# A long convolution and a Haar wavelet layer: the place of the bfloat16 row transform in TensorE's order, and the layout of the coefficients

### What does this kernel compute?

```python
def _L0_conv_ref(x, z, Xw1, ..., bias, L):
    ...
    hx = _implicit_filter(z, Xw1, Xb1, Xw2, Xb2, Xw3, Xb3, Xwo, Xfreq, t, deltas)
    hy = _implicit_filter(z, Yw1, Yb1, Yw2, Yb2, Yw3, Yb3, Ywo, Yfreq, t, deltas)
    k = jnp.einsum('ijk,imk->ijmk', hx, hy)[0]
    k = jnp.transpose(k, (2, 0, 1))
    fft_size = 2 * L
    k_f = jnp.fft.rfft2(k, s=(fft_size, fft_size)) / fft_size
    u_f = jnp.fft.rfft2(x.astype(jnp.float32), s=(fft_size, fft_size))
    y = jnp.fft.irfft2(u_f * k_f, s=(fft_size, fft_size))[..., :L, :L]
    out = y + x * bias[:, None, None]
    return out.astype(x.dtype)

def _L1_conv_ref(x, v, conv_w, tau):
    ...
    f1 = haar2d(x)
    acc = jnp.zeros_like(f1[:, :conv_w.shape[1]])
    for i in range(v.shape[0]):
        f3 = f1 * v[i]
        f4 = jnp.einsum('bchw,oc->bohw', f3, conv_w[i])
        f5 = jnp.sign(f4) * jax.nn.relu(jnp.abs(f4) - tau[i])
        acc = acc + f5
    y = haar2d(acc, inverse=True)
    return y + x

x = _L0_conv_ref(x, ...)      # x: (4, 64, 256, 256) float32
x = _L1_conv_ref(x, ...)      # v, tau: (2, 1, 1, 256, 256), conv_w: (2, 64, 64)
```

### What was edited?

On TensorE `haar_rows` of unit step - 2 is called behind `mix_channels`, where it was called at the end of the same step. `coef` has the two rows of a pair side by side as its innermost axis, and the copies, the additions and `haar_cols`, which now takes its weights with a stride of two elements, follow; the tables are permuted to match. On ScalarE `turn` is called last in a step. On VectorE the coupling of the half sides is called behind scaling, `combine_edge` ahead of `take_done`, and the odd edge turns come one step later. In the last batch, tiles that the forward units no longer use serve as 14 more result slots, and the kept convolution is loaded up to 17 steps ahead.

```diff
 def cols_bank(v):
-    return B_ROWS if v >= N_UNITS - 2 * UNITS and v % 2 else B_COLS
+    return B_ROWS if v >= LAST and v % 2 else B_COLS
 
 def done_bank(v):
-    return B_CONV if v >= N_UNITS - 2 * UNITS and v % 2 else B_DONE
+    return B_CONV if v >= LAST and v % 2 else B_DONE
 
     return n if n and bank(n - 1) == bank(n) else n - 1
+
+
+def result_slots():
+
+    uses, place = [0] * (RING + SPARE), {}
+    for v in range(N_UNITS):
+        n = (v - LAST) % (RING + SPARE)
+        slot = v % RING if v < LAST else (LAST + n) % RING if n < RING else n
+        place[v] = slot, uses[slot]
+        uses[slot] += 1
+    return place, uses
+
+
+def lead(v):
+
+    return 4 if v < LAST else 4 + min(SPARE - 1, (v - LAST) // 2)
 
...
             load_at[last_item + 2] = (b, n)
-            turn_at[last_item + 2 if n % 2 else last_item + 3] = (b, n)
+            turn_at[last_item + 3] = (b, n)
     return load_at, turn_at
...
 
-        coef = sb("coef", [P, 2, NBLK, 2 * ITEMS, 2, CH])
+        coef = sb("coef", [P, 2, NBLK, 2 * ITEMS, CH, 2])
         rows_fwd = sb("rows_fwd", [P, P], bf16)
...
 
+        spare = ([img[:, k, :, :] for k in range(6)] + [tile[:, k, :, :] for tile in (toep_x, toep_y, conv) for k in range(2)] +
+                 [rows[:, k, :, :, :].rearrange("p c m i -> p c (m i)") for k in range(2)])
+        assert len(spare) == SPARE
+
+        def result(v):
+            slot = result_place[v][0]
+            return done[:, slot, :, :] if slot < RING else spare[slot - RING]
+
         block = ctx.enter_context(nc.Block())
...
             def load_resid(v):
+                slot, uses = result_place[v]
                 sp.wait_ge(kept[v % 2], 16 * (v // 2 + 1))
-                after(sp, stored[v % RING], 16 * (v // RING))
-                sp.dma_start(done[:, v % RING, :, :], conv_dram[v]).then_inc(resid_loaded[v % RING], 16)
+                after(sp, stored[slot], 16 * uses)
+                if slot >= RING and uses == 0:
+                    sp.wait_ge(coef_ready, N_UNITS)
+                    for k in range(2):
+                        sp.wait_ge(kept[k], 8 * N_UNITS)
+                sp.dma_start(result(v), conv_dram[v]).then_inc(resid_loaded[slot], 16)
 
                 after(sp, done_ready, v + 1)
-                sp.dma_start(out[v], done[:, v % RING, :, :]).then_inc(stored[v % RING], 16)
+                sp.dma_start(out[v], result(v)).then_inc(stored[result_place[v][0]], 16)
 
...
                     store(inv_at[step - 2])
-                if step + 4 in inv_at:
-                    load_resid(inv_at[step + 4])
+                for v in [inv_at[step + k] for k in range(4, 4 + SPARE) if step + k in inv_at]:
+                    if inv_at.get(step + lead(v)) == v:
+                        load_resid(v)
                 if step in edge_load_at:
                     return_edge(*edge_back_at[step])
-            for s in range(RING):
-                sp.wait_ge(stored[s], 16 * len(range(s, N_UNITS, RING)))
+            for s in range(RING + SPARE):
+                sp.wait_ge(stored[s], 16 * result_uses[s])
 
...
                     o = g * SIDE
-                    two_rows = [coef[:, h, m, 2 * q + g, :, :].rearrange("p a c -> p (a c)") for m in range(NBLK)]
-                    mm(ps[:, spec_bank(k), o:o + EDGE], two_rows[0], fwd[:, 0, :], start=True, stop=False, skip_group_check=True)
-                    last = mm(ps[:, spec_bank(k), o + SIDE - EDGE:o + SIDE], two_rows[1], fwd[:, 1, :],
+                    four = [coef[:, h, m, 2 * q:2 * q + 2, :, g].rearrange("p g c -> p (g c)") for m in range(NBLK)]
+                    mm(ps[:, spec_bank(k), o:o + EDGE], four[0], fwd[:, 0, :], start=True, stop=False, skip_group_check=True)
+                    last = mm(ps[:, spec_bank(k), o + SIDE - EDGE:o + SIDE], four[1], fwd[:, 1, :],
                               start=False, stop=True, skip_group_check=True)
...
                     mix_channels(item_at[step + 1])
+                if step - 2 in fwd_at:
+                    haar_rows(fwd_at[step - 2])
                 if step + 2 in item_at:
...
                     inv_cols(inv_at[step])
-                if step - 2 in fwd_at:
-                    haar_rows(fwd_at[step - 2])
 
...
                 after(act, turned_ready, u + 1 - 2 * UNITS)
-                nc.scalar.copy(coef[:, h, :, :, :, 2 * cp:2 * cp + 2].rearrange("p b g a c -> p (b g a) c"),
-                               ps[:, B_COEF, :].rearrange("p (c n) -> p n c", c=2)).then_inc(coef_ready, 1)
+                nc.scalar.copy(coef[:, h, :, :, 2 * cp:2 * cp + 2, :].rearrange("p b g c r -> p c (b g) r"),
+                               ps[:, B_COEF, :].rearrange("p (c n r) -> p c n r", c=2, r=2)).then_inc(coef_ready, 1)
 
...
                 after(act, cols_psum, v - 1)
-                nc.scalar.copy(turned[:, v % 2, :, :, :].rearrange("p c b n -> p (b n) c"),
-                               coef[:, h, :, :, :, 2 * cp:2 * cp + 2].rearrange("p b g a c -> p (b g a) c")).then_inc(turned_ready, 1)
+                nc.scalar.copy(turned[:, v % 2, :, :, :].rearrange("p c b (g r) -> p c (b g) r", r=2),
+                               coef[:, h, :, :, 2 * cp:2 * cp + 2, :].rearrange("p b g c r -> p c (b g) r")).then_inc(turned_ready, 1)
 
...
                     take_coef(fwd_at[step - 3])
-                if step + 1 in inv_at:
-                    turn(inv_at[step + 1])
                 if step in item_at:
...
                     split_mid(fwd_at[step - 1])
+                if step + 1 in inv_at:
+                    turn(inv_at[step + 1])
 
...
                 dve.wait_ge(done_psum, v + 1)
-                dve.wait_ge(resid_loaded[v % RING], 16 * (v // RING + 1))
-                result = done[:, v % RING, :, :].rearrange("p c w -> p (c w)")
-                V.tensor_tensor(result, ps[:, done_bank(v), :], result, ALU.add).then_inc(done_ready, 1)
-
-            coarse = [coef[:, h, :, 0, 0, :] for h in range(2)]
+                slot, uses = result_place[v]
+                dve.wait_ge(resid_loaded[slot], 16 * (uses + 1))
+                V.tensor_tensor(result(v), ps[:, done_bank(v), :].rearrange("p (c w) -> p c w", c=2), result(v),
+                                ALU.add).then_inc(done_ready, 1)
+
+            coarse = [coef[:, h, :, 0, :, 0] for h in range(2)]
 
...
                     scale(item_at[step + 1])
+                for b in range(BATCH):
+                    if step == last_forward_step(b) + 8:
+                        dve.wait_ge(edge_back, 32 * (4 * b + 2))
+                        couple(b, lambda: dve.wait_ge(thresholded, b * 2 * ITEMS + ITEMS + 1), split_step, side_step)
+                        couple_sides(b)
+                if step in edge_turn_at:
+                    combine_edge(*edge_turn_at[step])
                 if step - 2 in inv_at:
                     split_low(fwd_at[step - 1])
-                if step in edge_turn_at:
-                    combine_edge(*edge_turn_at[step])
 
...
                 v = mixed[:, k % 3, :].rearrange("p (i r b n) -> p i r b n", i=PAR, r=2, b=NBLK)
-                G.tensor_tensor(coef[:, h, :, 2 * q:2 * q + 2, :, :].rearrange("p b g a c -> p g b (a c)"), v[:, 0], v[:, 1],
+                G.tensor_tensor(coef[:, h, :, 2 * q:2 * q + 2, :, :].rearrange("p b g c r -> p r b (g c)"), v[:, 0], v[:, 1],
                                 ALU.add).then_inc(thresholded, 1)
```

More of the change, by code:

```diff
@@ L19 @@
 N_ITEMS = BATCH * 2 * ITEMS
-RING = 7
+RING, SPARE = 7, 14
+LAST = N_UNITS - 2 * UNITS
 B_SPEC, B_ROWS, B_CONV, B_COEF, B_MIX, B_COLS, B_DONE = 0, 1, 2, 3, 4, 6, 7
@@ L115, in conv_wavelet_kernel @@
     fwd_at, inv_at, item_at = schedule()
+    result_place, result_uses = result_slots()
     img_nth, img_free_after = img_loads()
@@ L184, in conv_wavelet_kernel @@
         kept = [sem(f"kept{s}") for s in range(2)]
-        resid_loaded = [sem(f"resid_loaded{s}") for s in range(RING)]
-        stored = [sem(f"stored{s}") for s in range(RING)]
+        resid_loaded = [sem(f"resid_loaded{s}") for s in range(RING + SPARE)]
+        stored = [sem(f"stored{s}") for s in range(RING + SPARE)]
         rows_psum = sem("rows_psum")
@@ L272, in edge_rows @@
                 e = 2 * ITEMS if part else a + 2 * (ITEMS // 2)
-                return coef[0:1, h, block, a:e, :, :].rearrange("p g a c -> p g (a c)"), e - a
+                return coef[0:1, h, block, a:e, :, :].rearrange("p g c r -> p g (c r)"), e - a
             def load_edge(b, n):
@@ L608, in combine_edge @@
                                 ).then_inc(edge_ready, 1)
-            side = [coef[0:1, :, m, 0:2, :, :].rearrange("p h g a c -> p h (g a c)") for m in range(NBLK)]
+            side = [coef[0:1, :, m, 0:2, :, :].rearrange("p h g c r -> p h (g c r)") for m in range(NBLK)]
             def couple_sides(b):
@@ L620, in _ @@
             for step in range(STEPS):
[L621 to L625, removed]
                 if step - 1 in inv_at:
@@ L741, in coefficients @@
```

(2 more changed lines are left out.)

### Where does the old version spend its time?

How to read it: one execution, slowest core, us unless ns; L and a number is a source line. 1 busy time by engine, 2 the same in 40 slices (tenths; PEclk the granted TensorE clock), 3 DMA queues, 4 the chain that set the end, 5 groups by cost and what they waited for, 6 DMA issues and landing times.

```text
span 1970.7 us, 45485 instructions
## 1 busy us (share of the span) xinstructions
PE 1820.7 (92%) x16912; PEld 1687.7 (86%) x16912; DVE 1548.3 (79%) x1886; ACT 1563.3 (79%) x2564; POOL 1273.6 (65%) x772
## 2 busy tenths in 40 slices
PE   5999998899989999799999999889998999968875
PEld 4889997899989999699988999789998999957764
DVE  3435667798868888798976888989985888979974
ACT  2657777799968888699987888779996888869975
POOL 1336888789845556698973566678983556667720
PEclk9999998999999999899999999999999999989989
DMA  6998774577788988377788888567778899614357
GB/s 200 272 273 232 221 222 141 161 224 225 228 258 257 252 249 249 111 218 231 228 263 233 248 250 259 159 185 227 223 229 261 252 250 253 194 56 129 121 178 228
DMA packets 291512, 426.18 MB, mean 216 GB/s; under 512 B 25888, under 2 KB 159584, under 8 KB 291296
## 3 DMA queue, kind: packets, MB, share of 16 engines
q1 hardware_dynamic: 291296, 423.27, 72.2%
HBM read 287.67 MB, written 134.48 MB: 214 GB/s over the span
## 4 chain that ended last, share of the span: by engine, by line
PE 73%; DVE 8%; DMA 8%; issue 4%; ACT 4%; POOL 1%; SPq 1%; ACTq 0%; DVEq 0%
PE ps L410 11%; PE ps L361 10%; PE ps L370 10%; PE ps L419 9%; PE ps L383 7%; PE ps L397 7%; PE ps L360 5%; PE ps L372 5%; PE ps L398 5%; PE ps L427 4%; DMA out<-done 3%; DMA toep_y<-taps_dram 2%; DVE mixed L568 2%; DVE mixed L575 2%; DVE cols L584 1%
## 5 line engine op out<-in xcount | busy, mean ns | idle before, releaser
L659 POOL TENSOR_TENSOR mixed<-mixed,t_sb 128x1024 f32<-128x1024 f32 x256 | 498.1, 1946 | 301.2 <-ACT mixed L485 298.8
L652 POOL TENSOR_TENSOR rest<-conv,parts 128x512 f32<-128x512 f32 x256 | 419.8, 1640 | 296.6 <-ACT parts L461 275.0
L575 DVE SCALAR_TENSOR_TENSOR mixed<-mixed,signs 128x1024 f32<-128x1024 f32 x256 | 448.9, 1753 | 5.8 <-POOL mixed L659 5.6
L560 DVE SCALAR_TENSOR_TENSOR conv<-img,bias_sb,ps 128x256 f32<-128x256 f32 x512 | 222.7, 476 | 236.0 <-PE ps L372 225.0
L666 POOL TENSOR_TENSOR coef<-mixed 128x512 f32<-128x512 f32 x256 | 370.6, 1448 | 15.8 <-DVE mixed L575 15.8
L410 PE MATMUL ps<-mix,spec 64*128 64x128 f32 x4096 | 304.8, 289 | 58.8 <-DVE mixed L568 50.7
L361 PE MATMUL ps<-toep_x,img 128*128 128x128 f32 x2048 | 339.5, 279 | 9.1 <-DMA toep_x<-taps_dram 6.0
L495 ACT COPY turned<-coef 128x512 f32<-128x512 f32 x256 | 288.5, 1127 | 57.9 <-issue 32.3
L410 PEld LDWEIGHTS ps<-mix,spec 64*128 64x128 f32 x4096 | 256.2, 191 | 90.6 <-issue 38.2
L568 DVE TENSOR_TENSOR mixed<-ps,v_sb 128x1024 f32<-128x1024 f32 x256 | 310.0, 1211 | 5.3 <-PE ps L410 5.3
L370 PE MATMUL ps<-toep_y,rows 128*128 128x256 f32 x1024 | 308.0, 382 | 6.0 <-DMA toep_y<-taps_dram 5.7
(11 more groups left out here) (43 smaller groups left out, 2819.9 us busy)
## 6 DMA issues: line engine op xcount, KB each, us to landing
toep_y<-taps_dram SPq DMA_DIRECT2D x256, 256.0 KB, 4.7
conv_dram<-conv SPq DMA_DIRECT2D x256, 256.0 KB, 5.4
img<-in_x SPq DMA_DIRECT2D x128, 512.0 KB, 5.6
done<-conv_dram SPq DMA_DIRECT2D x256, 256.0 KB, 4.7
out<-done SPq DMA_DIRECT2D x256, 256.0 KB, 4.6
img<-in_x SPq DMA_DIRECT2D x128, 256.0 KB, 4.2
toep_x<-taps_dram SPq DMA_DIRECT2D x128, 256.0 KB, 4.2
toep_x<-taps_dram SPq DMA_DIRECT2D x128, 128.0 KB, 3.6
```

The lines of the kernel that those rows point to most:

```text
L575: V.scalar_tensor_tensor(mixed[:, k % 3, :], mixed[:, k % 3, :], 0.0, signs[:, k % 2, :], ALU.max, ALU.mult).then_inc(soft_ready, 1)
L652: G.tensor_tensor(rest[:, :], conv[:, u % 2, :, :].rearrange("p c w -> p (c w)"), parts[:, u % 2, 0, :], ALU.subtract).then_inc(rest_ready, 1)
L659: G.tensor_tensor(v, v, t_sb[:, h * ITEMS + q, :].unsqueeze(2).to_broadcast([P, 16, CH]), ALU.subtract).then_inc(diff_ready, 1)
```

### How long did it take before?

| | |
|---|---|
| time, median of 3 runs | 1974.91 us (1973.07 to 1975.95) |
| the profiled execution's own time, and its span | 1972.54 us, 1970.7 us |
| PE, PEld, DVE, ACT, POOL busy | 92%, 86%, 79%, 79%, 65% of the span |
| DMA moved | 426.18 MB, 216 GB/s on average |
| 450 to 560 us, all three kinds of work at once | PE 109.90, ACT 102.75, DVE 98.99 us of 110; granted clock 1.00 |
| 200 to 214 us, forward units and items | TensorE without a gap, a step of 5.95 us |
| 1900 to 1971 us, inverse units alone | PE 50.13, ACT 47.10, DVE 42.04 us of 71; granted clock 0.93; DMA share 0.76 |
| waits of DVE in L591 for the reloaded convolution, behind 1900 us | 19.6 us |
| waits of TensorE for the coupling of the coarse rows (L601), whole span | 10.2 us, 4 times |
| `turn` (L495), `take_coef` (L471) on ACT, mean of one | 1127 ns, 608 ns |

### Did it help?

Run time went up by 14.8%.

The changed kernel takes 2264.55 us (median of 4 runs, 2262.70 to 2270.24) against 1973.99 us before; the ratio is 1.148, 95% interval 1.146 to 1.151. The profiled execution took 2262.70 us with a span of 2260.8 us. No engine has more work to do; TensorE's busy time rises only from 1820.7 to 1873.8 us, and the span by 290.

What follows compares the result with a forecast made beforehand. The prediction took TensorE to run without a gap in full steps, with ScalarE almost full beside it. Losses of 302 us less gains of 31 gave +271 us, hence 2240 us, range 2140 to 2310.

Steps and rivals of the forecast that it cites:

- Full steps: TensorE's row transform waits for three ScalarE copies: about 1.0 us idle in each of some 174 full steps, +174 us.
- Steps with an inverse and no mixing: 15 steps with an inverse but no mixing lose about 1.5 us each, +22 us.
- Forward units alone: Forward steps alone grow from 3.33 to 5.4 us, 2.4 us of it waiting; over 38 steps, +75 us.
- Forward units and items: 26 forward steps with mixing but no inverse lose about 1.2 us each, +31 us.
- The end: Behind 1900 us the spare result slots remove the waits for residual loads, -15 us.
- Batch ends: Later means and the earlier last transform spare perhaps 4 us at each of four batch ends, -16 us.

### Why was the prediction right, and two of its terms wrong in size?

**The cause.** The prediction said that the row transform of unit s-2, called at the head of TensorE's step s, must wait for ScalarE to empty its single PSUM bank (the copy L503, `take_coef`), behind two other copies that can start only when TensorE's previous step is over. That is the main cause of the 290 us: with this call alone put back at the end of the step the changed kernel took 1958.2 us instead of 2264.6, and with the move alone the old kernel took 2255.5 (one execution) instead of 1970.9, its median beside these runs. What it waits for was shown as well: with the copy of the bank made ScalarE's first call of a step the time fell to 2052.4 us (one execution), TensorE's order untouched. Called behind mixing for unit s-3, the transform itself waited for nothing, and the kernel took 1973.0 us, as before within the interval and 15 us more than with the transform at the end of the step. "Behind mixing instead of ahead of it" is a small matter; what the change did is to call the transform nearly a step earlier. No run left room for a large effect of the new layout or of the order of the products: with both kept, the kernel took 2052.4 and 1973.0 us.

The Trainium skill ("TensorE: Matmul & The Clock Gate", section "Architectural detail: the array is 16× 32×32, not 1× 128×128", on engine queue depths) calls ScalarE's and VectorE's queues strict FIFO. The trace agrees: in the full step that begins at 760.20 us the copy of the bank had its input since 755.2, and ran only at 762.29, behind the copy of the inverse columns (L533) and the high split (L493).

**Full steps, forecast 1.0 us idle and +174 us: too much.** The trace shows 0.69 us idle ahead of the row transform, and a step of 7.17 us against 6.41 where `conv_rows` has four products, or 8.06 against 7.31 where it has eight. Over 174 steps 0.75 us is some 131 us, 43 less than forecast. The forecast took ScalarE's three copies as they stood in the trace of before, 1.86 us from the first start to the last end. There the second of them, the high split, also had to await the row transform of an older unit, which frees its buffer and ended at 485.29, with the split at 485.38. At its new place that transform is long done, and the copies run packed in 1.60 us (761.29 to 762.89). Steps with an inverse and no mixing were taken as 1.5 us longer and became about 1.9 longer, 7.12 against 5.18. The stretch from the first inverse columns to the last row transform holds these steps and two of the four batch ends (4 us each in the forecast): the forecast for it was 174 + 22 - 8 = +188 us, and the trace has +166.

**Forward units alone, forecast +75 us: too little, for the clock was left out.** It came to +110. The wait was right: forecast 2.4 us from the start of the convolution's last columns to the end of the copy, and the trace has 2.44 (101.75 to 104.19), 2.20 of it idle. But the step is 6.92 us and not 5.4, because the 3.0 us of products were counted at the clock of before. At a gap of 2.20 us the granted clock of the stage is 0.74, so TensorE runs a part of each step at 1.2 GHz: the products take 4.72 us. The kernel with the move alone has the same 0.74. With the gap cut to 1.57 us, by the bank's copy as ScalarE's first, they take 3.10 at a clock of 1.00. The forecast also counted 38 such steps (at 2.07 us they would be 79 us, and it has 75), but only 33 intervals between row transforms lie ahead of the first mixing; they grew from 118.5 to 225.6 us. The Trainium skill ("TensorE: Matmul & The Clock Gate", section "A second HAM failure mode: psum-queue depth-cycling") says that short idle times between groups of matmuls can make the clock swing between its two levels. The trace agrees, with 0.74 of full speed on average: behind the gap eight products of the convolution's rows take 2.02 us for 1.11 before, while the last pair of its columns takes 0.38 us in both.

**Forward units and items, forecast +31 us.** Measured +33; the idle time in such a step was 1.12 us for 1.2 forecast.

**The end, forecast -15 us.** Measured -16.7 behind the last mixing, and -16.8 with the transform put back. VectorE's waits there for the reloaded convolution, 19.6 us before, are gone. The kernel with the move alone lacks the spare slots; it has 17.5 us of these waits and gains 1.7 us.

**Batch ends, forecast -16 us: about right, but as much was lost elsewhere.** Read from the trace with the transform put back, against that of before: the stretch from the first mixing to the first inverse columns, which holds the first batch end, is 2.3 us shorter, and that from the last row transform to the last mixing, which holds the last, 4.7 us. By the starts of the inverse columns the two ends between gain 6.3 and 3.7 us. Even so the stretch that holds these two is 11.3 us longer than before. At three places half a batch from the batch ends this trace loses 4.1, 4.8 and 4.4 us. There the inverse columns wait for VectorE's low part of the columns: these three waits sum to 20.5 us, against 14.3 before, and account for about half of the loss. The forecast had no term for these places.

It had none for the following either: the weights of the column transform, read with a stride of two elements, take longer. The weight loads of that line before (contiguous) and with the new layout (minimum, median and maximum in ns):

```profile
L397 PEld LDWEIGHTS ps<-fwd,coef x1024: 186/189/338, 151.3 to 1872.4; 128*128 128x128 f32 x171
```

```profile
L429 PEld LDWEIGHTS ps<-fwd,coef x1024: 192/196/337, 150.9 to 1876.2; 128*128 128x128 f32 x171
```

The transform's other line of loads goes from a median of 192 to 196 ns. With four loads of each that is 0.04 to 0.05 us in each step with an item (6.46 against 6.41, and 7.35 against 7.31; also 7.17 against 7.13 with the move in both), some 8 us over 174 full steps. Which of the later means, `combine_edge` ahead of `take_done` and the later `turn` makes the gains and the losses was not tried.

**The sum.** That 2264.55 us lies only 25 us above the forecast of 2240 is partly luck: the full steps came out some 43 us below their term, the forward units alone 35 us above theirs, and some 13 us were lost where the forecast had no term.

### What carries over to other kernels?

When a call moves in the order of one engine, find, for each of its semaphores, the call that releases it and what must run ahead of that call on its own engine; a call that moves to the head of a step may wait for copies that start only when the engine's own previous step is over. The order of the producer's engine is a remedy as well as that of the consumer, here a smaller one: the copy moved to the front of ScalarE's step gave back 212 us, the transform back at the end of TensorE's step 306. A hole that repeats in each step of a light stage has to be priced with the clock that comes with it.

### What was not expected of the hardware?

- The clock fell with a small change of the gap: idle times of 2.20 us in steps of 6.92 went with a granted clock of 0.74, idle times of 1.57 us in steps of 4.67 with 1.00, for the same products. TensorE's busy share is about the same in both, 27.76 of 40 us and 26.25 of 40, because the slower clock fills the time.
- With a stride of two float32 elements in the stationary operand a weight load took a median of 196 ns instead of 189 in one line and 192 in the other; the loads of mixing, whose layout did not change, stayed at 188. The Trainium skill ("SBUF — State Buffer", section "Specifications (TRN2)", on cachelines) asks for at least two hits in each line of 16 bytes for full bandwidth, and a stride of two such elements has two; the runs show a small cost all the same, 2 to 4% of a load.
- `turn`, ScalarE's gather of 128 x 512 elements, fell from a mean of 1127 to 649 ns once it wrote runs of contiguous elements instead of stepping by 256 elements from each element to the next. In the changed kernel:

```profile
L527 ACT COPY turned<-coef 128x512 f32<-128x512 f32 x256 | 166.0, 649 | 57.0 <-issue 33.4 <-DMA coef<-edge 12.1 <-DVE coef L651 11.5
```
